# Rope rounds two and two around the feed-forward transposes, which move from the normed tokens' buffer to the modulation weights'; output products wait per transpose

### Which function is being tuned?

```python
x = L0_attn_x                                   # 1 x 2048 x 256
mod = (_silu(L0_c) @ L0_wmod).reshape(1, 6, 1, -1)
h = _layernorm(x) * (1 + ca) + sa               # sa, ca, ga, sb, cb, gb = mod (gates bounded away from 0)
q_c = _rmsnorm(h @ wq_down.T, q_norm_w);  kv_c = _rmsnorm(h @ wkv_down.T, kv_norm_w)
q = concat(q_c @ wq_up.T, rope(q_c @ wq_rope.T))          # 16 heads, 128 + 64
k = concat(k_nope, rope(h @ wk_rope.T));  k_nope, v = kv_c @ wkv_up.T
probs = softmax(causal(q @ k.T / sqrt(192)))
x = x + ga * ((probs @ v) @ wo.T)
h = _layernorm(x) * (1 + cb) + sb
x = x + gb * qlinear(silu(qlinear(h, gate)) * qlinear(h, up), down)   # hidden size 704, int32 codes
```

### What does the change do?

The list of jobs has two rope rounds ahead of the feed-forward transposes and two behind. The transposes of gate and up lie over WMOD, the modulation weights, whose last reader is a product far ahead of them. So the two waits for the stores (`ffn_stored`) ahead of the copies into woT are gone; the sync engine still waits for them at the end of the block. On ScalarE the copies of the down transposes come ahead of the square roots and of round 2's copy. The output products wait each for their own two transposes instead of the last two for all.

```diff
-            FTh = hT[:, :, :].rearrange("p a b -> p (a b)")
+            FTh = WMOD[:, :, :].rearrange("p a n -> p (a n)")
...
-                      ("ABS", "VV"), ("ROPE", "VV"), ("PROJ2", "A" * (TT // 4)), ("QK", "V" * NC), ("ROUND", "R" * (GH - 1)), ("FFN", "A" * 9),
-                      ("ROUND2", "R"), ("WOT", "AV" * (H // 8)), ("QK2", "V" * NC), ("WOT2", "AV" * (H // 8)), ("WVO", "VA" * (PAIRS // 4)))
+                      ("ABS", "VV"), ("ROPE", "VV"), ("PROJ2", "A" * (TT // 4)), ("QK", "V" * NC), ("ROUND", "R" * (GH // 2)), ("FFN", "A" * 9),
+                      ("ROUND2", "R" * (GH // 2)), ("WOT", "AV" * (H // 8)), ("QK2", "V" * NC), ("WOT2", "AV" * (H // 8)), ("WVO", "VA" * (PAIRS // 4)))
...
             def j_round(r):
-                return j_halved("ROUND", r, GH - 1)
+                return j_halved("ROUND", r, GH // 2)
...
                     for k in range(6):
                         turned_weights(k)
+                    for k in range(6, 9):
+                        turned_weights(k)
                     root_of_squares(1)
                     copy_without_rope(e, 2, ps[:, j_round(2) % 8, :])
-                    for k in range(6, 9):
-                        turned_weights(k)
-                    e.wait_ge(ffn_stored, 32)
                     turned_outputs(0)
...
                     multiply_rope(v, 3, ps[:, j_round(3) % 8, W:2 * W])
-                    e.wait_ge(ffn_stored, 32)
                     turned_outputs(1)
...
-                    for r in range(GH - 1):
+                    for r in range(GH // 2):
                         project_round(r)
...
-                    project_round(GH - 1)
+                    for r in range(GH // 2, GH):
+                        project_round(r)
...
                     turn_outputs(range(H // 4, H // 2))
-                    wait_emptied(e, j_wot(H // 2 - 1))
-                    wait_emptied(e, j_wot(H // 2 - 2))
                     for k in range(PAIRS // 2):
+                        wait_emptied(e, j_wot(2 * k))
+                        wait_emptied(e, j_wot(2 * k + 1))
                         b = bank(J_WVO + k)
```

### What did one profiled run look like?

One profiled execution on the slowest core, in us unless ns is written; L12 is line 12 of the kernel. 1 busy time (PEld: TensorE's weight loads), 2 busy tenths in 40 slices (PEclk: granted clock), 3 DMA queues, 4 the chain that ended last, 5 costly groups with the idle time before them and its releaser, 6 DMA issues.

```text
span 1075.6 us, 16612 instructions
## 1 busy us (share of the span) xinstructions
PE 1017.5 (95%) x5550; PEld 661.9 (62%) x5550; DVE 850.2 (79%) x1337; ACT 763.8 (71%) x1227; POOL 789.8 (73%) x451
## 2 busy tenths in 40 slices
PE   5969999899999999999999999999999898799998
PEld 5967655455556554655565655655556454778887
DVE  5768998789798879989899989998899894453343
ACT  3567887768778878788787888888788866352342
POOL 2242697879799989898999999999899884440400
PEclk9889999999999999999999999999999999899999
DMA  9552102111111121212021110211412015620000
GB/s 273 189 197 60 45 21 61 56 49 37 54 60 55 35 81 31 74 36 75 16 60 40 52 33 26 75 36 55 138 55 66 16 40 168 221 79 21 20 16 24
DMA packets 81748, 73.77 MB, mean 69 GB/s; under 512 B 21472, under 2 KB 70112, under 8 KB 81408
## 3 DMA queue, kind: packets, MB, share of 16 engines
q1 hardware_dynamic: 78720, 65.11, 19.6%
q0 software_dynamic: 1824, 5.78, 1.5%
q10 hardware_dynamic: 1120, 1.84, 0.5%
HBM read 40.58 MB, written 15.07 MB: 52 GB/s over the span
## 4 chain that ended last, share of the span: by engine, by line
PE 50%; POOL 19%; issue 9%; DVE 7%; DMA 4%; ACT 3%; SPq 1%; POOLq 0%; DVEq 0%; ACTq 0%
PE ps L1452 19%; POOL acc L1683 15%; PE ps L1489 13%; PE ps L413 5%; PE ps L433 3%; PE ps L356 3%; PE ps L1439 2%; POOL QL L611 2%; DVE ring L1541 2%; PE ps L1479 2%; PE ps L1468 2%; DVE top L1557 1%; DMA wt_lo_first<-ffn_scratch 1%; ACT ring L1628 1%; DMA Ls<-l_scratch 1%
## 5 line engine op out<-in xcount | busy, mean ns | idle before, releaser
L1683 POOL TENSOR_TENSOR acc<-acc,ring 128x1024 f32<-128x1024 f32 x203 | 487.3, 2401 | 31.2 <-ACT ring L1628 9.9
L1628 ACT ACTIVATE ring<-ring 128x1024 f32<-128x1024 f32 x272 | 288.2, 1062 | 93.0 <-DVE ring L1541 91.7
L1541 DVE TENSOR_TENSOR ring<-ring,ps 128x1024 f32<-128x1024 f32 x272 | 324.9, 1206 | 4.5 <-PE ps L1479 1.1
L1623 ACT ACTIVATE ring<-ps 128x512 f32<-128x512 f32 x544 | 295.4, 596 | 30.3 <-DVE top L1557 16.2
L1557 DVE TENSOR_TENSOR top<-ps,top 128x512 f32<-128x512 f32 x420 | 277.3, 684 | 32.0 <-PE ps L1452 19.9
L1489 PE MATMUL ps<-ring,KN 128*64 128x512 f32 x1088 | 267.0, 609 | 3.2 <-ACT Osb L1634 3.2
L1452 PE MATMUL ps<-QH,k_hi 128*128 128x512 f32 x544 | 239.8, 441 | 14.6 <-ACT ring L1623 13.2
L1452 PE MATMUL ps<-QL,k_hi 128*128 128x512 f32 x544 | 214.2, 394 | 0.0
L1452 PE MATMUL ps<-QH,k_lo 128*128 128x512 f32 x544 | 213.1, 392 | 0.0
L1452 PEld LDWEIGHTS ps<-QH,k_hi 128*128 128x128 f32 x544 | 102.6, 189 | 138.5 <-issue 75.5
L1489 PEld LDWEIGHTS ps<-ring,KN 128*64 128x64 f32 x1088 | 65.2, 136 | 114.7 <-issue 91.9
(11 more groups left out here) (194 smaller groups left out, 1274.6 us busy)
## 6 DMA issues: line engine op xcount, KB each, us to landing
XW<-XS SPq DMA_DIRECT2D x128, 64.0 KB, 1.9
Qf<-RS SPq DMA_DIRECT2D x128, 64.0 KB, 2.0
o_scratch<-Osb SPq DMA_DIRECT2D x32, 256.0 KB, 2.2
RB<-r_scratch SPq DMA_DIRECT2D x62, 128.0 KB, 2.8
outputs_first<-o_scratch SPq DMA_DIRECT2D x12, 512.0 KB, 6.6
RT<-in_rope_q_dram SPq DMA_DIRECT2D x15, 256.0 KB, 3.2
QS<-qt_scratch SPq DMA_DIRECT2D x14, 256.0 KB, 3.0
X<-in_L_attn_x_dram SPq DMA_DIRECT2D x4, 512.0 KB, 9.1
```

Of the source, the lines that this page charges most:

```text
L1541: v.tensor_tensor(piece, piece, ps[:, MB:MB + 2, :], ALU.subtract).then_inc(shifted, 1)
L1623: e.activation(ring[:, PLACE[n], o, :], ps[:, bank_of("score", n, o), :], ACT.Copy).then_inc(copied, 1)
L1628: e.activation(piece, piece, ACT.Exp, scale=SCALE).then_inc(probs_ready, 1)
L1683: e.tensor_tensor(a, before, ring[:, PLACE[m], :, :], ALU.add).then_inc(probs_summed, 1)
```

### How long did it take before?

| | |
|---|---|
| time, median of 3 runs (lowest to highest) | 1079.03 us (1078.13 to 1083.68) |
| profiled execution: time, span | 1077.45 us, 1075.6 us |
| granted TensorE clock, mean of the span | 0.986 |
| busy: PE, DVE, ACT, POOL | 95%, 79%, 71%, 73% |
| last ScalarE copy of the preparation ends | 78.67 us |
| first score product of the attention stage starts | 79.05 us |

### What did the forecast say?

The prediction took the preparation's end as bounded by GpSimd's chain and the query stores, to about 78.5 us; 1079.0 - 0.2 (earlier start) + 0.6 x 2 (slow clock) gave about 1080 us, range 1076 to 1083.5.

### Did it help?

The kernel needs nearly the same time, 0.31% less.

The changed kernel takes 1076.53 us (median of 20 runs, 1072.66 to 1078.38) against 1079.19 us for the kernel before in the same runs; the ratio is 0.9969, with a 95% interval of 0.9958 to 0.9981. That is 2 to 4.5 us less: small, but a gain, where the prediction had about 1 us of loss. The profiled spans are 1075.6 us before and 1073.8 after.

A forecast was written before the change was run, and what follows sets the result against it.

The forecast's parts named there:

- Everything after it is untouched: Main stage after the preparation, which ends at 79.05 us: only a shifted start or changed starting state could move the end.
- held by the query stores at 78.5 us: End of preparation: the sync queue waits 3.9 us for query stores, last issued at 74.12, leaving about 0.2 us to win.
- The floor: End of preparation: the sync queue's wait for the query stores, to about 78.5 us, leaves 0.2 us of 3 to win.
- Half of the output products would run early: Preparation: half run before the last rope round is rounded; the rest and a copy end near 75.9 us, against 78.67.
- The slow clock would meet the first scores: Main stage start: TensorE at half clock after idling 75.5 to 78.9 us, costing some 2 us; a little likelier than not.
- 0.6 x 2 us: Main stage start: chance 0.6 times some 2 us more for the first six score products and round at slow clock.
- GpSimd's chain of the last rope round: Preparation: GpSimd starts at 65.99 us behind the swap of round 2 and stays busy to 70.0, whatever ScalarE does.
- under half a per cent: Whole kernel: time within 0.5% of the kernel before, chance 0.87; faster 0.06, slower 0.07.

### Why was the prediction wrong?

**What the change won, and where.** The changed kernel is 0.31% faster (0.9969, 0.9958 to 0.9981), about 2.7 us by the medians. In the profiled pair most of that comes from a place that the change does not touch, a job change of the attention stage near 205 to 217 us, where TensorE goes from one tile of queries with half of the heads to the next: it takes 12.60 us before and 8.94 after. The main cause is that the waits per output product put more wait instructions into TensorE's stream (312 instead of 309 in the trace). Three idle waits put into the kernel before, and nothing else, gave 1077.06 us against 1080.33 (0.9974, 0.9955 to 0.9993), though they show as one more instruction only.

Either way one 16 KB load of TensorE's instructions, a DMA packet, moves from 2.5 us to about 1 us behind the issue of the DMAs that spread the inverses of the softmax sums. With the late load the last packet of the spread ended 4.10 to 4.26 us behind the issue, with the early one 3.07 to 3.46 in three of four traces. GpSimd, which waits for the spread, is then held 1.3 to 1.6 us instead of 2.5, TensorE's stop behind it is shorter (2.41 us instead of 3.25 in the profiled pair), and its granted clock stays at 1.00 (2.4 GHz) where it fell to 1.2 GHz for most of the next 7 us (0.53). When GpSimd's step was moved so that it doesn't wait for the spread, the kernel before took 1074.96 us against 1079.86 (0.9970), and with the three waits on top of that 1075.31: no further gain that these runs show.

**"Everything after it is untouched, so only a shift of that start, or of the state in which the main stage begins, can move the end."** This is the step of the prediction that failed. No instruction after the preparation was changed, but the length of the stream ahead of it was, and with it the moment of a later instruction load, which in the profiled pair was worth 3.66 us at one job change. The page of the profile counts those loads (44 packets in queue q8), and I read past them.

**The start of the attention stage would move by 0.2 us, held by the query stores at 78.5 us.** It moved by 0.46 us, from 79.05 to 78.59, but this says little: in a second profile of the kernel before it was 81.49. The floor was taken as fixed and moved with the change: the sync engine's wait for the last store took 3.8 to 4.6 us in the five traces with the old rounds and the old waits, and 2.0 to 2.4 in the three traces of kernels with a part or all of the change (2.0 after, ending near 76.6). Why is not shown. In both profiled runs of the pair the last copy of the output products set the start (it ended at 78.67 and 78.29 us).

**Half of the output products would run early, and the rest be done by 75.9 us.** They did not run early: the products start at 73.52 us, because they stand behind the output transposes in TensorE's program, and those ended only at 73.59. The transposes in turn stood behind others that waited 3.01 us for the last copy of a rope round, which waits for GpSimd's low part of the first round (the copy starts at 68.23), a wait that I missed. They then ran at half clock (16 records in 3.62 us instead of 1.91). The term was also too small: the sum takes 0.9 us for the two remaining products, and one takes 0.92 us (3.67 us for four in the kernel before), so that it would have ended near 76.7.

**The slow clock would meet the first scores, at 0.6 x 2 us.** The clock did fall in the longer idle time of TensorE, but earlier, over 64 to 74 us, and the first scores ran at 1.00 (1.2 us charged, none paid). Without this term the sum would have read 1078.8 us, a gain of 0.2 and not of 2.7.

**What was right.** GpSimd's chain of the last rope round did not move (sum of round 2 at 65.99 before and 66.19 after), so the copies that became free 4 us earlier brought nothing to the end. That the change stays under half a per cent came true by luck, as the 0.31% stem in the profiled pair mostly from a place that the sum left out.

**What stays open.** The waits per product seem to shorten the preparation as well. From the first rope product to the first score, six traces with the old waits show 27.05 to 29.6 us and the two with the new ones 26.4 and 25.2; in three of the six the products ran at half clock (5.36 to 5.51 us for four). How the 2.7 us split on average between this and the job change, the runs do not tell, as single executions of one kernel differ by several microseconds. With the waits per product alone the kernel took 1076.06 us against 1080.33 (0.9967, 0.9949 to 0.9985), as much as the whole change wins, yet its one trace gained nothing at the job change: the load was early, but the spread came late (4.43 us) behind a DMA that took 1.9 us to issue. The kernel with the new rounds and place but the old waits took 1078.92 us against 1080.33 (0.9986, 0.9967 to 1.0005), so those two parts add nothing that is clear. That the load delays the spread by sharing a DMA engine with it is argued, as the trace names no engine. What the lists of packets show is that in all four traces with the late load 124 of the spread's 128 packets had ended when the load ended, and the last four followed one after another. The Trainium skill, "DMA: Bandwidth & Descriptors", section "Queues, rings and completion order", says that each DMA engine takes whole packets from its queues in turn; that fits a 0.97 us packet holding up a share of the spread by about that time (GpSimd waited 0.98 us longer before). Why one or three more instructions move the load by 11 to 14 is not explained.

### What carries over to other kernels?

A change that adds instructions on an engine can move that engine's later instruction loads (here one instruction moved one load by 14), and these are DMA traffic: when a late stage is faster or slower without a changed line, compare where the loads fall beside the small DMAs that somebody waits for. Test it by padding with waits that are already met before crediting the change itself. Better than padding is to take the wait out of reach: one GpSimd step moved behind the next sum won as much as the whole change (0.9970), and with it the job change took as long with a late load as with an early one (7.23 and 7.10 us).

### What did the runs show of the hardware?

TensorE's 44 instruction loads are 16,384 bytes each, one per about 256 of its instructions, and one packet takes 0.88 to 1.73 us in the two compared traces. The Trainium skill, "Runtime: NRT & Kernel Launch", section "Instruction fetch mechanics", says that the engines refill in blocks of 16 KiB or 256 instructions over a DMA queue of their own and that the cost of crossing a block is mostly hidden. The packets of this trace agree on the size. TensorE itself runs through the load without a gap (5.00 us busy in 200 to 205 us before), but the cost was not hidden here, as it fell on a data transfer: a spread that landed about 1 us late, with a job change of 11.3 to 12.6 us instead of 8.7 to 8.9.

A microsecond of waiting can cost more than itself: TensorE's stops at the job change differ by 0.84 us between before and after (3.25 and 2.41), but the clock that followed was 0.53 in one and 1.00 in the other, and 20 against 44 matrix instructions started in the next 7 us. The length of a stop alone does not decide it. At this place the clock fell behind the first stop of 1.98 to 2.05 us in four traces of four, and in none of the four whose stops last at most 1.22 us; but near 295 us all eight traces have a stop of 2.01 to 2.26 us, and only three of them lose the clock.

Two waits can share one instruction: three waits added in the program show as one more semaphore instruction of TensorE in the trace (310 instead of 309).
